# First attention of a two-layer block kernel: value products of two key steps in one block, at every second step

**Profiler page.** One profiled execution on the slowest core, in us unless ns is written; L12 is line 12 of the kernel. 1 busy time (PEld: TensorE's weight loads), 2 busy tenths in 40 slices (PEclk: granted clock), 3 DMA queues, 4 the chain that ended last, 5 costly groups with the idle time before them and its releaser, 6 DMA issues. The chain is left out here.

```text
span 1154.0 us, 15343 instructions
## 1 busy us (share of the span) xinstructions
PE 1066.9 (92%) x5508; PEld 711.7 (62%) x5508; DVE 808.5 (70%) x1155; ACT 606.9 (53%) x837; POOL 212.6 (18%) x164
## 2 busy tenths in 40 slices
PE   7889898999999998799999799999999978999997
PEld 6443333333333333487888588888888856788885
DVE  7588888888888881657666666474737566777766
ACT  3336777777777777422222454353535245666663
POOL 4200101101011000234544000000000035644430
PEclk8879999999999999889999999999999999999999
DMA  4000000000000000304331100000000022854541
GB/s 139 0 1 1 1 1 1 1 1 1 1 1 1 1 1 1 111 24 153 118 118 60 27 11 19 1 18 0 0 0 1 1 60 69 205 145 137 141 127 59
DMA packets 27624, 50.73 MB, mean 44 GB/s; under 512 B 7184, under 2 KB 14096, under 8 KB 27568
## 3 DMA queue, kind: packets, MB, share of 16 engines
q1 hardware_dynamic: 27568, 49.99, 14.7%
HBM read 48.61 MB, written 1.38 MB: 43 GB/s over the span
## 5 line engine op out<-in xcount | busy, mean ns | idle before, releaser
L801 DVE TENSOR_REDUCE ac_mxp<-ps 128x2 f32<-128x1024 f32 (+1 forms) x337 | 311.1, 963 | 56.3 <-PE ps L617 56.2
L776 ACT ACTIVATE ac_p<-ps 128x1024 f32<-128x1024 f32 x256 | 248.0, 1024 | 69.7 <-PE ps L628 66.4
L617 PE MATMUL ps<-a_kk,ac_qa 64*128 64x512 f32 x512 | 163.9, 477 | 35.7 <-DVE ac_mxp L801 31.1
L617 PEld LDWEIGHTS ps<-a_kk,ac_qa 64*128 64x128 f32 x512 | 68.9, 188 | 150.1 <-DVE ac_mxp L801 120.5
L1282 ACT ACTIVATE e_a<-ps 128x512 f32<-128x512 f32 x102 | 61.1, 599 | 155.4 <-PE ps L325 154.6
L628 PE MATMUL ps<-ac_qb,a_kk 64*128 64x512 f32 x512 | 136.7, 437 | 3.2 <-ACT ac_p L776 1.6
L642 PE MATMUL ps<-ac_p,a_vall 128*32 128x512 f32 x1024 | 136.8, 608 | 0.1
L1196 DVE TENSOR_TENSOR e_hl<-e_hf,e_hh 128x512 fp32r<-128x512 f32 x96 | 99.2, 1073 | 40.1 <-ACT e_hh L1301 39.4
L325 PE MATMUL ps<-h_hi,e_wh 128*128 128x512 f32 x272 | 108.6, 399 | 0.0
L325 PE MATMUL ps<-h_lo,e_wh 128*128 128x512 f32 x272 | 107.9, 397 | 0.0
L325 PE MATMUL ps<-h_hi,e_wl 128*128 128x512 f32 x272 | 106.9, 393 | 0.0
(11 more groups left out here) (270 smaller groups left out, 1797.6 us busy)
## 6 DMA issues: line engine op xcount, KB each, us to landing
e_cwb<-e_cwd SPq DMA_DIRECT2D x64, 256.0 KB, 3.8
e_raw<-in_experts SPq DMA_DIRECT2D x34, 256.0 KB, 2.6
e_cwb<-e_cwd SPq DMA_DIRECT2D x16, 512.0 KB
e_raw<-in_experts SPq DMA_DIRECT2D x17, 384.0 KB, 3.1
mo_w<-in_wmod SPq DMA_DIRECT2D x2, 1536.0 KB, 8.6
x_tok<-in_x SPq DMA_DIRECT2D x2, 512.0 KB, 4.6
out_x<-s_o SPq DMA_DIRECT2D x2, 512.0 KB, 3.2
ap_rk<-in_rep_k SPq DMA_DIRECT2D x1, 512.0 KB, 8.3
```

The costliest lines, as they stand in the source:

```text
L617: last = nc.tensor.matmul(ps[:, bank + i, :], qa[rows, u % 2, j * P:(j + 1) * P], kk[g % 2][rows, h, half * HALF:(half + 1) * HALF], start ...
L776: nc.scalar.activation(probs[:, step % SLOTS, pair::2, :], ps[:, bank:bank + 2, :], ACT.Exp, scale=SCALE).then_inc(score_free, 1)
L801: nc.vector.tensor_reduce(flat[:, p:p + size], ps[:, bank:bank + size, :], AX.X, ALU.max)\
```

**Old kernel.**

| what | value |
|---|---|
| time, median of 3 | 1157.38 us (1157.35 to 1161.06) |
| profiled execution: its own time, its span | 1155.84 us, 1154.0 us |
| granted TensorE clock, mean of the span | 0.976 |
| busy: TensorE (PE) | 1066.9 us, 92% |
| busy: VectorE (DVE) | 808.5 us, 70% |
| busy: ScalarE (ACT) | 606.9 us, 53% |
| busy: GpSimd (POOL) | 212.6 us, 18% |

**Computes.**

```python
q = (X @ Wq).reshape(B, S, 32, 8).transpose(0, 2, 1, 3)
k = (X @ Wk).reshape(B, S, 8, 8).transpose(0, 2, 1, 3)
v = (X @ Wv).reshape(B, S, 8, 8).transpose(0, 2, 1, 3)
k = jnp.repeat(k, 4, axis=1)
v = jnp.repeat(v, 4, axis=1)
scores = jnp.einsum('bhqd,bhkd->bhqk', q, k) / np.sqrt(8)
weights = jax.nn.softmax(scores, axis=-1)
out = jnp.einsum('bhqk,bhkd->bhqd', weights, v)
```

**Change tried.** At a step with an odd number, the products of the steps three back and two back are issued one after the other; at a step with an even number none is issued. The two products left over after the last step are issued as before.

```diff
                     scores(u, kt, 1, 1 - tile)
                     for x in blocks[2:]:
                         max_blocks(x)
-                    values(u * STEPS + kt - LAG)
+                    if kt % 2:
+                        for step in range(u * STEPS + kt - 2 * LAG + 1, u * STEPS + kt - LAG + 1):
+                            values(step)
             for step in range(UNITS * STEPS - LAG, UNITS * STEPS):
                 values(step)
```

**Effect.** The kernel now needs 3.2% more time.

| what | before | after |
|---|---|---|
| time, median | 1157.37 us (1156.23 to 1161.06, 4 runs) | 1194.54 us (1187.67 to 1199.84, 4 runs) |
| profiled execution: its own time, its span | 1155.84 us, 1154.0 us | 1187.67 us, 1185.9 us |

The ratio is 1.0318, with a 95% interval of 1.0277 to 1.0358: 37.2 us slower. The profiled execution after is the fastest of its four. What follows explains its 31.9 us; where the slower ones lost up to 12 us more isn't in a trace.

A forecast was written before the change was run, and what follows sets the result against it. No engine was taken as full: TensorE and VectorE hold each other up. About 0.28 us more for each of 64 pairs of steps, 18 us in all, gave 1175 us, range 1150 to 1197.

The forecast's parts named there:

- VectorE's stock: First attention's steps: at most three banks of maxima, 1.82 us of reductions, against a values block of 1.9 us.
- The rival: Values block: ScalarE, with two slots of scores, 2.05 us of exponentials, runs dry too; no chance of its own given.
- the even step: Step without values: runs at VectorE's own pace and gains no more than its 0.40 us of idle.
- VectorE's idle time: Ahead of its reductions: 2.9 us of TensorE less 1.82 us leaves 1.1 us per two steps, before 2 x 0.40.
- 64 pairs at the same price: First attention's steps: about 0.28 us more for each of 64 pairs of steps, 18 us in all.
- its dry slots: ScalarE's two slots, 2.05 us of exponentials, expected to run dry in the values block; no loss in time given.
- The granted clock: Steps of the first attention: given as 1.00 in the profile, with no loss of clock in the sum.
- The other side: If TensorE's own work sets the pace: 0.37 us off each of 64 pairs, 24 us, about 1134 us; chance of faster 0.17.
- The second product: Behind the first in a values block: adds a little under the first's 1.00 us, say 0.9, sparing 0.1 us.
- The spared entry into a block: Entries into values blocks are halved; each costs the weight load about 0.27 us of idle.

**Why the direction was right and the size too small.**

**Main cause.** Two value products in a row, a double block, hold TensorE for 1.85 us, and the products that write the next score maxima for VectorE stand behind them in TensorE's program. VectorE has at most three banks of maxima to reduce, 1.82 us, and part of that is used up before the block begins (1.33 us were left at the start of one block), so it runs dry behind every double block. In a unit of eight key steps at full clock VectorE's eight waits, 3.18 us together, became four of 4.90 us together, and the unit went from 23.68 to 25.40 us. With the two products in the same odd step but apart, it took 23.88 us, and the kernel 1160.04 us in place of 1194.54 us: of the 37 us, all but 3.5 us hang on the two products standing side by side.

**That VectorE's stock sets the loss: right where there are maxima to find.** The rival was ScalarE, whose two slots of scores run dry in the same block. With the exponentials cut to half of their columns, a unit took 23.70 us with single products and 25.36 us with double ones, about the same difference as with whole exponentials (1.66 against 1.72 us).

**That the even step, which has no value product now, gains no more than its own wait: right.** Behind the end of the double block, the next two steps show no wait of VectorE for its maxima until the next double block.

**VectorE's idle time, forecast at 1.1 us per two steps in place of 0.80 us: too small.** Its four waits in a unit were 1.28, 1.21, 1.31 and 1.10 us, 4.90 us together against 3.18 us before. That is 0.43 us more per two steps, where 0.28 us was forecast. One of the four is VectorE's wait for the transposed output of the unit before, which now comes right behind a double block: 1.21 us in place of 0.36 us. It and the other small products that stand there were left out of the sum. The price was not the same in all units either: 1.7 us in a unit like this one, 1.1 us in the four in which a key head is spread as well, and 1.4 us in the four that alternate with those (24.0 to 25.4 us), so ten units at full clock gave 13.4 us, 0.33 us per two steps.

**64 pairs at the same price: wrong, the pairs aren't alike.** The step that failed is the sum "0.28 us more for each of 64 pairs of steps, 18 us in all", from a price for steps with maxima alone. Where that price applies, in 52 pairs of steps in thirteen units, the loss apart from the clock was 18.5 us, already the forecast for all 64; what the sum put at nothing came on top:
- In the last two units, where maxima run out, ScalarE is the one that runs dry (three waits of it in the last unit grew by 0.87, 0.85 and 0.85 us), and the loss was 2.40 and 2.55 us, 4.9 us together. The forecast named its dry slots and gave them no price. Cutting the exponentials to half did not cure it: single against double products were 12.49 and 14.39 us in the last unit, because two slots of shorter exponentials bridge less of the block. With whole exponentials and the products apart it took 15.92 us, against 14.40 us before and 16.95 us with the double block.
- The granted clock was taken as 1.00 throughout. It fell to 0.50 around some double blocks, and three units at a mean of 0.88 to 0.94 took about 6.5 us more than they would have at 1.00. With every product for the maxima issued twice, which fills TensorE's waits ahead of the block, thirteen units with the same double blocks ran at 1.00, so the block alone is not the cause; what sets off a fall stays open. The first steps lost 3.6 us, in which one more such block falls (3.60 us long in place of 1.92 us).

**The other side, 1134 us if TensorE's work set the pace: did not come.** The second product did cost less than the first, 0.85 us against 1.00 us, as that way supposed; but TensorE's busy share fell from 90.6 to 89.8 us of 100. It waits more, so what it was spared was not on the path. The spared entry into a block, put at 0.27 us, did not show at all: the idle time ahead of the loads of the value weights rose from 0.27 to 0.47 us per step.

Together the profiled execution lost 18.5 us in thirteen units for VectorE, 4.9 us in the last two, 6.5 us of clock and 3.6 us in the first steps, less 1.6 us elsewhere: 31.9 us. It was the fastest of its four; where the rest up to the median's 37 us went is not shown, as those executions left no trace, and their mean granted clocks (0.963 to 0.973, against 0.971 in the traced one) do not follow their times.

**What to carry to other kernels.**

When work is grouped on one engine, compare the length of the unbroken block with the stock of every engine that it feeds, counted from the moment at which the last buffer came free; whatever exceeds it is lost once per group, however much switching the group spares. Price the groups by stage, as another engine may run dry where the first has nothing to do. And allow for the granted clock: where the feeding engine waits more, it may fall in places, and here that was a fifth of the traced loss.

**What the runs showed of the hardware.**

TensorE's granted clock fell from 1.00 to 0.50, the lower of its two levels, in the middle of a stage in which it was busy for 22.47 of the 25.40 us of a unit. In the 3 us up to one fall, with no single wait longer than 0.40 us, it was busy 0.60, 1.00 and 0.62 us; the double block behind it took 3.33 us in place of 1.92 us. With its waits filled by repeated products in all steps, thirteen units with the same double blocks ran at 1.00, and only the units that could not be filled fell, to 0.93 and 0.91; filled in even steps alone, five units were still at 0.94. Yet the last unit of the changed kernel, with TensorE busy for 12.78 of 16.95 us, ran at 1.00. The Trainium skill, "TensorE: Matmul & The Clock Gate", Part 1 (the HAM clock gate), says that "the default state is throttled, and activity releases the throttle"; in the fall shown the trace agrees, with 0.50 behind the waits and 0.92 again in the microsecond in which the block ended, TensorE busy throughout it. What no run here tells is why the kernel before, whose TensorE was busy 90.6 us of 100, had no such fall in its steps after 100 us.
